# Weights of the second experts asked for at the beginning of the self-attention ahead of them

## What was changed

The tiles of the weights and biases are allocated before `self_attention`, so that their memory doesn't overlap its tiles. The four loads are issued by SyncE as the first thing in `m`, behind the two loads of the gate. The `place_blocks` of the second experts issues no load.

```diff
@@ self_attention, block.sync
                 sp.dma_start(r.gate_w[:, :], r.gate_w_from).then_inc(R["gate_in"].sem, 16)
                 if not r.first:
                     sp.dma_start(r.gate_b[:, :], r.gate_b_from.partition_broadcast(P)).then_inc(R["gate_in"].sem, 16)
+                if r.load:
+                    r.load(sp)
@@ class Routing
+        self.weights, self.load = None, None
@@
+def expert_weights(nc, ctx, d, r):
+
+    def sb(name, *shape):
+        return ctx.enter_context(nc.sbuf_tensor(f"g_{name}", [P, *shape], FP32))
+
+    w1, w2, b1, b2 = sb("w1", E2, F2), sb("w2", E2, F2 // P, D), sb("b1", E2, F2), sb("b2", E2, D)
+    held = Signal(nc.alloc_semaphore(name="g_weights_in"), 64)
+
+    def load(sp):
+        sp.dma_start(w1[:, :, :], d["w1"]).then_inc(held.sem, 16)
+        sp.dma_start(w2[:, :, :, :], d["w2"]).then_inc(held.sem, 16)
+        sp.dma_start(b1[:, :, :], d["b1"].partition_broadcast(P)).then_inc(held.sem, 16)
+        sp.dma_start(b2[:, :, :], d["b2"].partition_broadcast(P)).then_inc(held.sem, 16)
+
+    r.weights, r.load = (w1, w2, b1, b2, held), load
@@ experts_two
-        w1, w2, b1, b2 = sb("w1", E2, F2), sb("w2", E2, K, D), sb("b1", E2, F2), sb("b2", E2, D)
-        held = Signal(nc.alloc_semaphore(name="g_weights_in"), 64)
-
-        def load(act):
-            act.dma_start(w1[:, :, :], d["w1"]).then_inc(held.sem, 16)
-            act.dma_start(w2[:, :, :, :], d["w2"]).then_inc(held.sem, 16)
-            act.dma_start(b1[:, :, :], d["b1"].partition_broadcast(P)).then_inc(held.sem, 16)
-            act.dma_start(b2[:, :, :], d["b2"].partition_broadcast(P)).then_inc(held.sem, 16)
-
-        place_blocks(nc, sh, r, load)
+        w1, w2, b1, b2, held = r.weights
+        place_blocks(nc, sh, r, lambda act: None)
@@ perceiver
+            expert_weights(nc, routed, d, r)
             self_attention(nc, sh, "m", dict(M_CFG, route=r))
             experts_two(nc, sh, d, out, r)
```

## What the kernel has to compute

```python
def _L1_ffn_ref(x, ...):
    h = _layernorm(x, ln1_g, ln1_b)
    ...                                    # self-attention with 16 heads
    x = x + o @ w_o + b_o
    h = _layernorm(x, ln2_g, ln2_b).reshape(B * S, D)
    logits = h @ gate_w + gate_b
    topv, topi = jax.lax.top_k(logits, TOPK)           # TOPK = 2 of E = 8
    gw = jax.nn.softmax(topv, axis=-1)
    ew = jnp.sum(jax.nn.one_hot(topi, E, dtype=h.dtype) * gw[..., None], axis=1)
    hid = jax.nn.relu(jnp.einsum('td,edf->etf', h, W1) + b1[:, None, :])
    out_e = jnp.einsum('etf,efd->etd', hid, W2) + b2[:, None, :]
    moe = jnp.einsum('etd,te->td', out_e, ew)
    return x + moe.reshape(B, S, D)
```

## The kernel as it stood

| | |
|---|---|
| median of 3 runs | 3481.99 us (3476.82 to 3485.15) |
| profiled execution | 3482.19 us, its span 3480.4 us |
| TensorE, weight loads | 82%, 65% busy |
| VectorE, ScalarE, GpSimd | 64%, 46%, 40% busy |
| DMA | 159.70 MB, mean 46 GB/s |
| HBM | 103.35 MB read, 53.48 MB written |

### Its profile

The page is one execution under the profiler, slowest core; times in us unless marked ns, Lnnn a source line. Parts: engine busy times, 40 slices in busy tenths (PEclk is TensorE's granted clock), DMA queues, the critical chain, the costliest instruction groups (busy, mean ns, idle before and its releaser), DMA issues. The chain is left out here.

```text
span 3480.4 us, 84988 instructions
## 1 busy us (share of the span) xinstructions
PE 2842.1 (82%) x28352; PEld 2251.4 (65%) x28352; DVE 2217.9 (64%) x6112; ACT 1615.0 (46%) x4701; POOL 1396.0 (40%) x2320
## 2 busy tenths in 40 slices
PE   7999999999766507995999999999996776674990
PEld 4666666666555407994777787777785665553770
DVE  4777677766599725664767667776765555765442
ACT  4656666666455403332444344444444555663440
POOL 1222222222077760006777677777752221222106
PEclk9999999999888658997999999999997998986995
DMA  2000000000011165652111111111100000002212
GB/s 87 19 18 19 23 18 18 18 18 19 2 48 50 51 214 143 174 165 58 36 29 35 33 29 36 35 34 29 36 17 1 1 0 5 17 17 101 60 51 73
DMA packets 158458, 159.70 MB, mean 46 GB/s; under 512 B 23457, under 2 KB 137377, under 8 KB 157473
## 3 DMA queue, kind: packets, MB, share of 16 engines
q1 hardware_dynamic: 80432, 70.74, 7.1%
q0 software_dynamic: 20480, 41.98, 4.2%
q10 hardware_dynamic: 57328, 44.19, 3.9%
HBM read 103.35 MB, written 53.48 MB: 45 GB/s over the span
## 5 line engine op out<-in xcount | busy, mean ns | idle before, releaser
L1790 ACT ACTIVATE y_prob<-y_ps_s,y_mx 128x514 f32<-128x514 f32 x256 | 176.3, 689 | 452.3 <-DVE y_mx L1998 452.3
L1923 POOL DMA_INDIRECT y_picked<-f_ys,idy x256 | 246.2, 962 | 308.2 <-POOLq L98 265.8
L2298 POOL DMA_INDIRECT f_xs<-acc,f_idx x256 | 264.0, 1031 | 131.3 <-issue 80.7
L83 POOL TENSOR_TENSOR x_px<-x_prob,consts 128x64 f32<-128x64 f32 x256 | 75.7, 296 | 560.3 <-ACT x_prob L1124 560.3
L1604 PEld LDWEIGHTS y_ps_o<-y_v,y_pT 128*128 128x128 f32 x2048 | 250.3, 192 | 59.8 <-issue 42.3
L1604 PE MATMUL y_ps_o<-y_v,y_pT 128*128 128x64 f32 x2048 | 273.5, 277 | 10.9 <-DVE y_om L2091 9.6
L1124 ACT ACTIVATE x_prob<-x_ps_s,x_mx 128x289 f32<-128x289 f32 x512 | 250.3, 495 | 45.9 <-DVE x_mx L1285 42.4
L1292 DVE COPY x_pT<-x_ps_t 128x512 f32<-128x512 f32 x256 | 177.1, 692 | 146.3 <-PE x_ps_t L912 142.1
L1998 DVE TENSOR_REDUCE y_mx<-y_ps_s 128x1 f32<-128x514 f32 x256 | 176.0, 687 | 66.0 <-PE y_ps_s L1576 64.1
L1798 ACT ACTIVATE y_pT<-y_ps_t 128x512 f32<-128x512 f32 x256 | 152.7, 596 | 139.4 <-PE y_ps_t L1590 139.3
L898 PE MATMUL x_ps_s<-x_kT,x_wide 32*128 32x289 f32 x1024 | 195.5, 458 | 3.1 <-issue 3.1
(11 more groups left out here) (489 smaller groups left out, 8372.1 us busy)
## 6 DMA issues: line engine op xcount, KB each, us to landing
fe_xg<-f_xs SPq DMA_DIRECT2D x320, 64.0 KB, 2.2
f_ys<-fe_yk ACTq DMA_DIRECT2D x160, 128.0 KB, 2.3
x_ctxT<-ctx_dram SPq DMA_DIRECT2D x32, 514.0 KB, 3.5
y_ctxT<-ctx_dram SPq DMA_DIRECT2D x32, 514.0 KB, 3.5
f_weights<-w_one_dram ACTq DMA_DIRECT2D x1, 10240.0 KB, 29.6
ge_xg<-g_xs SPq DMA_DIRECT2D x72, 64.0 KB, 1.8
g_ys<-ge_yk ACTq DMA_DIRECT2D x72, 64.0 KB, 1.5
f_xs<-acc,f_idx POOLq DMA_INDIRECT x256
```

The costliest lines, as they stand in the source:

```text
L1790: ins = act.activation(prob[:, p, :, :], ps_s[:, 2 * p:2 * p + 2, 0:M], ACT.Exp, bias=mx[:, p:p + 1], accum_out=den[:, s, b, p:p + 1])
L1923: pool.indirect_dma_start(out=picked[:, t % 2, k * D:(k + 1) * D], out_offset=None, in_=ys, in_offset=bass.IndirectOffsetOnAxis(ap=idy[:, ...
L2298: pool.indirect_dma_start(out=self.xs, out_offset=bass.IndirectOffsetOnAxis(ap=self.idx[:, t, k:k + 1], axis=0), in_=self.normed[:, t, :], ...
```

## Measured

The kernel needs nearly the same time, 0.37% less.

The kernel after takes 3468.57 us (median of 10 runs, 3464.94 to 3473.55) against 3481.36 us (10 runs, 3476.81 to 3489.57). The ratio is 0.9963 with a 95% interval of 0.9952 to 0.9973: 12.8 us faster, between 9 and 17.

The account below looks back on a forecast made before the run. The prediction took the DMA queues to set the placing stage's end, with zeros held behind the weights. 3482.0 us less 12.2 there, plus 0.5 in the self-attention, gave 3470.3 us; predicted 3470, between 3464 and 3477 us.

Parts of the forecast that it names:

- The stage waits for the zeros, so it waits for the weights ahead of them: Placing stage: zero tiles, asked for behind the weights, need 17.5 us against 1.5 us with free queues; removing weights gives 12 us.
- In these 20 us nothing but the DMA is busy: Placing stage before the second experts: only the DMA is busy, 0.90 of its time, at 365 GB/s.
- the sum: Whole program: 3482.0 us, less 12.2 in the placing stage, plus 0.5 at the self-attention's start, gives 3470.3 us.
- So it waits for the weights: Placing stage: having to wait for the zeros, it waits for the weights, whose last piece needs 18.9 us to land.
- The new end of the stage, 10.3 us after its beginning: Placing stage: SyncE's zeros issued by 3204.9 us, 1.5 to 2 to land, about 1.2 for barrier; experts begin near 3208.
- 0.5 us of cost where the loads went: Start of last self-attention: VectorE waits for the gate's bias ahead of the weights while engines fetch instructions; 0.5 us.
- The fear that the bias or the instructions come through only with the loads, 17 us late: Start of last self-attention: either delays all engines' path some 17 us, giving 3487 us; chance of slower 0.04.

## Afterwards

### Why the prediction was right

The main cause of the 12.8 us is that 6.5 MB of loads no longer run in the short placing stage ahead of the experts: that stage took 9.56 us instead of 22.42, 12.86 us less. The same bytes loaded there once more, into tiles that nothing reads, took the kernel back to 3482.6 us (ratio to the kernel before 1.0006, 0.9995 to 1.0017). With the memory allocated early but the loads left in the placing stage it took 3481.9 us (1.0008, 0.9992 to 1.0024). So it is the place of the transfer in time that counts, and not the tiles' place in memory.

Forecast were 3470 us, a gain of 11.7; measured were 3468.6, a gain of 12.8 (9 to 17). That the 12.8 us of the medians and the 12.86 us of the stage agree so closely may be chance: with the self-attention 1.45 us and the experts 1.1 us longer, the pair of traces gives 10.3 us for the changed stages, and the interval holds both.

- **"The stage waits for the zeros, so it waits for the weights ahead of them."** The first half was right. SyncE waited 14.0 us for its zero tiles before and 1.2 after; ScalarE's landed in 17.5 us before and in 1.7 after. The second half was too narrow. Six of the eight tiles are in SyncE's queue and had no load ahead of them there; with the same loads made a second time in this stage by ScalarE they too needed 15.0 us (median). So the hold reaches across the queues.
- **"In these 20 us nothing but the DMA is busy."** This was read too widely. The row for these 20 us has VectorE busy for 4.67 and GpSimd for 2.57 us, as the stage's computing runs until 3204.96 us. The statement holds for the 15.2 us behind that, and the sum uses only these.
- **"So it waits for the weights", and for nothing else.** This step was incomplete. With the stores of zeros left out and the loads still in the stage, the experts' first matmul came 20.0 us after the stage's beginning, against 24.7 before and 11.9 after the change. The last bias and the experts' first tile of rows, which the loads held as well (6.1 us to landing instead of 1.8), both landed just ahead of it, 19.9 us after the beginning. Only 4.7 us hung on the zeros alone. That a mere change of order in the stage could not have won the other 8.1 us is what this suggests, but no run made that change. The sum did not suffer, because the change takes both holders away at once; that is the change's doing and not the account's.
- **The new end of the stage, 10.3 us after its beginning.** Measured 9.56. SyncE waited 1.2 us from the end of its last issue for its zero tiles, instead of the 1.5 to 2 put down for their landing. The experts began 1.2 us after that, as put down for the barrier. Together these are 2.4 us instead of 3.1: the landing was mis-sized by 0.7 us.
- **0.5 us of cost where the loads went.** VectorE's wait for the gate's bias, just ahead of the loads in SyncE's queue, grew from 0.47 to 0.79 us; in the three traces with loads at this place it is 0.78 to 0.84, in the three without 0.19 to 0.47. So the size of this term was about right. The self-attention as a whole took 309.1, 308.9 and 310.1 us with the loads and 307.7, 309.1 and 307.8 without. The 309.1 among the latter is the kernel that only takes the memory of the weights early, so the traces part more cleanly by the tiles' places in memory than by the loads. The experts took 175.2 to 175.9 us with the memory early and 174.5 before. The forecast put nothing on the places. Whether they cost anything is not shown: each is a single trace, and the kernel with the memory early and the loads late took 1.0008 (0.9992 to 1.0024) of the time before.
- **The fear that the bias or the instructions come through only with the loads, 17 us late.** It did not happen: the bias landed in 3.2 us instead of 2.9 while 341 GB/s ran behind it, and VectorE was busy for 11.91 us of the stage's first 20 in both kernels, so that nothing on its path came 17 us late.

The two profiled spans differ by 17.2 us, 4.4 more than the medians. 7.0 us of them lie ahead of the changed stages, where the programs are the same. Whoever reads a gain of some tenths of a per cent has to take it from the stage, not from two spans.

### What to carry to other kernels

A load in a short stage between two barriers can cost more than its own wait: here small transfers that the barrier waits for, in other queues as well, came through late beside it. Ask for it in an earlier long stage with idle DMA, if the memory can be spared, and look afterwards for two things: whether a small load just ahead of it is waited for, and what now ends the short stage. Before reckoning with a mere reordering, ask who needs the data next: by the run without the zeros, 8.1 of the 12.9 us would have stayed here, though no run tried the reordering itself.

### What the runs showed of the hardware

- With the 6.5 MB loaded a second time in the placing stage, from ScalarE's queue, a 64 KB store from SyncE needed 15.0 us (median) while the loads were under way. In the kernel after, without loads in the stage, one from ScalarE's queue needed 1.7 us. The Trainium skill, "DMA: Bandwidth & Descriptors", section "Queues, rings and completion order", says that a DMA engine takes turns between its queues packet by packet, and that a semaphore's increment lands only after every earlier write of that DMA engine, across its queues. Of six such stores the first landed 8.6 us ahead of the last load, which agrees with the turns. But turns alone would let a small store through soon, and these took 11.1 to 16.3 us; whether the second part is what held them, no run here separates.
- The queues were not held alike. In that kernel with the second loads the 64 KB stores took 17.7 us (median) from ScalarE's queue, which had the loads ahead of them, and 15.0 us from SyncE's, but GpSimd's scatters of rows only 7.2 us, against 2.2 us as the median of all 64 scatters.
- Loads that spread one row over 128 partitions ran as fast as plain ones here. In the kernel before, the second 2 MB weight landed 5.3 us after the first, and the 2 MB bias 5.0 us after that (3197.72 + 8.5, 3198.12 + 13.4, 3198.60 + 17.9).
